# A graph-network kernel's first stage: a ring of six buffers in place of five, and the order of a slot's stores and the next load

## What was changed

The rings of `nodes_in` get six buffers in place of five, except `centred`, the input of the edge part's transposes, which gets three; ScalarE now waits for the transposes of three chunks back before it writes `centred`. SyncE's turn of slot n first stores slot n's results and then waits for the landing of slot n - 1's stores and loads `x`, now for slot n + 5. POOL's own code is unchanged: it still runs four chunks ahead in its loop, with the ring's size in its wait. The loops are unrolled by six in place of five.

```diff
--- before.py
+++ after.py
@@ -47,7 +47,7 @@
 
 
 NC = 10
-NB = 5
+NB = 6
 NB_OUT = 10
 NCHUNKS = N // (P * NC)
 TAIL = N - NCHUNKS * P * NC
@@ -56,7 +56,6 @@
 assert SRC_BUFS == 4 and ECHUNKS % SRC_BUFS == 0 and NGROUPS == 4
 
 assert 0 < T - NCHUNKS * NC <= NGROUP
-assert ((NCHUNKS - 2) // NB * NB + 2 + NB) * NC <= T + 2 * EC
 
 XT = D + HEADS
 XD = D + HEADS
@@ -126,6 +125,7 @@
 
 
 LAG = 3
+assert ((NCHUNKS - 2) // NB * NB + 2 - LAG + NB) * NC <= T + 2 * EC
 
 
 class Slot:
@@ -609,7 +609,7 @@
     src_rows = [m.sb(f"src_rows{i}", [P, NC, XT]) for i in range(NB)]
     pair_rows = [m.sb(f"pair_rows{i}", [P, NC, PAIR]) for i in range(NB)]
     dst_rows = [m.sb(f"dst_rows{i}", [P, NC, XD]) for i in range(NB)]
-    centred = [m.sb(f"centred{i}", [P, NC, D]) for i in range(NB)]
+    centred = [m.sb(f"centred{i}", [P, NC, D]) for i in range(NB // 2)]
     dst_at = [m.sb(f"in_dst_at{i}", [P, NC], I32) for i in range(NB)]
     turned = [m.sb(f"turned{i}", [P, NGROUP, P]) for i in range(2)]
     e_turned = [m.sb(f"e_turned{i}", [P, NGROUP, P]) for i in range(2)]
@@ -666,13 +666,7 @@
     with nc.Block(no_gpsimd_drain=True) as block:
         @block.sync
         def _(sp):
-            def body(now, _1, _2, _3, coming):
-                if coming and coming.node:
-                    ch = coming.node
-
-                    wait_apart(sp, k.sp_past, src_stored[ch.buf], 16 * ch.turn)
-                    wait_apart(sp, k.sp_past, stored[ch.buf], 16 * ch.turn)
-                    sp.dma_start(pair_rows[ch.buf][0:ch.parts, 0:ch.tiles, 0:D], ch.rows(x, slice(0, D))).then_inc(x_in[ch.buf], 16)
+            def body(now, _1, _2, _3, _4, coming):
                 if now and now.node:
                     ch = now.node
                     part = (slice(0, ch.parts), slice(0, ch.tiles))
@@ -684,10 +678,16 @@
                     wait_apart(sp, k.sp_past, e_kept, ch.c + 1)
                     sp.dma_start(by_dst[:, bass.ds(ch.c * NC, columns(ch)), :],
                                  dst_rows[ch.buf][:, 0:columns(ch), :]).then_inc(e_stored[ch.buf], 16)
+                if coming and coming.node:
+                    ch = coming.node
+
+                    wait_apart(sp, k.sp_past, src_stored[ch.buf], 16 * ch.turn)
+                    wait_apart(sp, k.sp_past, stored[ch.buf], 16 * ch.turn)
+                    sp.dma_start(pair_rows[ch.buf][0:ch.parts, 0:ch.tiles, 0:D], ch.rows(x, slice(0, D))).then_inc(x_in[ch.buf], 16)
 
             for sem in spent:
                 sp.sem_clear(sem)
-            lagged_chunks(sp, body, lead=4)
+            lagged_chunks(sp, body, lead=5)
             for h in range(-(-EC // NC)):
                 wait_apart(sp, k.sp_past, e_stored[h], 16)
             sp.dma_start(first.dst[0][:, :, :], by_dst[:, 0:EC, :]).then_inc(first.streamed[0], 16)
@@ -925,7 +925,7 @@
                 if edge and g < edge.groups():
                     j0, n = edge_group(edge, g)
                     for j in range(j0, j0 + n):
-                        ins = act.activation(centred[edge.buf][:, j, :], dst_rows[edge.buf][:, j, 0:D], ACT.Relu,
+                        ins = act.activation(centred[edge.buf % (NB // 2)][:, j, :], dst_rows[edge.buf][:, j, 0:D], ACT.Relu,
                                              bias=s[:, 8, NC + j:NC + j + 1])
                     ins.then_inc(e_norm_done, 1)
 
@@ -934,7 +934,7 @@
                     act.wait_ge(biased, next_.n + 1)
 
                     if next_.edge:
-                        wait_past(act, e_turn_done, groups_until(next_.edge.c - NB))
+                        wait_past(act, e_turn_done, groups_until(next_.edge.c - NB // 2))
                 for g in range(NGROUPS):
                     if now:
                         turn(now, g)
@@ -971,7 +971,7 @@
                     pe.wait_ge(e_norm_done, q + 1)
                     wait_past(pe, e_turn_kept, q)
                     for i in range(n):
-                        ins = pe.transpose(ps_e[:, i * D:(i + 1) * D], centred[edge.buf][:, j + i, :], k.ident[:, :])
+                        ins = pe.transpose(ps_e[:, i * D:(i + 1) * D], centred[edge.buf % (NB // 2)][:, j + i, :], k.ident[:, :])
                     ins.then_inc(e_turn_done, 1)
 
             def multiply(slot, g):
```

## The computation

```python
def reference(x, src, dst, ...):
    edge_index = jnp.stack([src, dst])
    h = jnp.maximum(_layernorm(x), 0.0)
    x = x + _L0_gnn_ref(h, edge_index, ...)   # attention: needs xt[src], alpha_src[src], alpha_dst[dst]
    h = jnp.maximum(_layernorm(x), 0.0)
    x = x + _L1_gnn_ref(h, edge_index, ...)   # masked messages
    return x

# in _L0_gnn_ref
    xt = (x @ W.T + bias).reshape(n, H, C)
    alpha_src = jnp.sum(xt * a_src, axis=-1)
    alpha_dst = jnp.sum(xt * a_dst, axis=-1)
    alpha = leaky_relu(alpha_src[row] + alpha_dst[col], 0.2)
    # softmax over the edges of one col; out = segment_sum(xt[row] * alpha, col)
```

## Where the time went without the edit

| | |
|---|---|
| time, median of 3 runs | 3119.2 us (3116.59 to 3124.67) |
| the profiled execution's own time | 3122.65 us |
| its span in the trace | 3120.9 us |
| POOL busy | 2166.0 us, 69% |
| VectorE (DVE) busy | 1942.1 us, 62% |
| TensorE (PE) busy | 1297.3 us, 42% |
| ScalarE (ACT) busy | 1195.2 us, 38% |
| mean granted TensorE clock | 0.675 of full speed |

### Its profile

The page is one execution under the profiler, slowest core; times in us unless marked ns, Lnnn a source line. Parts: engine busy times, 40 slices in busy tenths (PEclk is TensorE's granted clock), DMA queues, the critical chain, the costliest instruction groups (busy, mean ns, idle before and its releaser), DMA issues. The chain is left out here.

```text
span 3120.9 us, 35990 instructions
## 1 busy us (share of the span) xinstructions
PE 1297.3 (42%) x8254; PEld 1190.2 (38%) x8254; DVE 1942.1 (62%) x5782; ACT 1195.2 (38%) x2708; POOL 2166.0 (69%) x1973
## 2 busy tenths in 40 slices
PE   5777777412122221222234343344334433430766
PEld 5777777412111211122234333233333323320655
DVE  7666667687777767676757454445444443530999
ACT  5766666434333433333322211121122112111887
POOL 6776667677777777777778888888888888874000
PEclk9888878556555655556566666666566656665999
DMA  7888887534434443444333333333334444424996
GB/s 231 312 287 283 287 279 276 179 132 163 137 131 134 166 132 130 131 142 147 107 95 60 62 61 62 63 61 61 62 61 73 80 81 79 81 35 92 294 335 211
DMA packets 332502, 452.00 MB, mean 145 GB/s; under 512 B 43206, under 2 KB 272128, under 8 KB 327390
## 3 DMA queue, kind: packets, MB, share of 16 engines
q1 hardware_dynamic: 216542, 312.63, 29.2%
q0 software_dynamic: 113088, 137.57, 21.9%
q10 hardware_dynamic: 2752, 0.60, 0.1%
HBM read 209.19 MB, written 261.01 MB: 151 GB/s over the span
## 5 line engine op out<-in xcount | busy, mean ns | idle before, releaser
L1518 POOL DMA_INDIRECT sums<-me_out,me_to x392 | 634.2, 1618 | 150.4 <-issue 110.3
L705 POOL DMA_INDIRECT dst_rows<-in_x_dram,in_dst_at x392 | 373.2, 952 | 171.2 <-issue 113.9
L1510 POOL DMA_INDIRECT me_prod<-node_pairs,me_at x392 | 389.8, 995 | 121.5 <-issue 118.5
L1114 POOL DMA_INDIRECT node_pairs<-at_out,put_at x392 | 388.1, 990 | 119.4 <-issue 119.1
L282 POOL DMA_INDIRECT at_src<-by_src,src_at x392 | 374.7, 956 | 134.8 <-issue 118.5
L1400 PE MATMUL at_ps_t<-ident,at_h 128*128 128x128 f32 x392 | 102.0, 404 | 758.8 <-ACT at_h L1373 666.4
L1400 PEld LDWEIGHTS at_ps_t<-ident,at_h 128*128 128x128 f32 x392 | 72.1, 212 | 775.1 <-ACT at_h L1373 774.7
L1726 PE MATMUL me_ps_q<-w_dst,me_turned 128*128 128x128 f32 x784 | 141.7, 345 | 362.6 <-DVE me_prod L1641 362.6
L1582 DVE SCALAR_TENSOR_TENSOR me_same<-me_ps_r,me_keys,upto 128x128 f32<-128x128 f32 x392 | 115.3, 348 | 270.3 <-PE me_ps_r L1702 270.3
L1726 PEld LDWEIGHTS me_ps_q<-w_dst,me_turned 128*128 128x128 f32 x784 | 130.6, 254 | 372.4 <-issue 367.2
L1737 PE MATMUL me_ps_v<-me_msg,me_same 128*128 128x130 f32 x784 | 172.2, 351 | 202.4 <-DVE me_msg L1654 202.4
(11 more groups left out here) (258 smaller groups left out, 4567.5 us busy)
## 6 DMA issues: line engine op xcount, KB each, us to landing
node_pairs<-pair_rows SPq DMA_DIRECT2D x39, 1300.0 KB, 7.6
at_dst<-by_dst SPq DMA_DIRECT2D x28, 924.0 KB, 8.5
by_src<-src_rows SPq DMA_DIRECT2D x39, 660.0 KB, 4.7
by_dst<-dst_rows SPq DMA_DIRECT2D x39, 660.0 KB, 8.7
sums<-blank SPq DMA_DIRECT2D x28, 910.0 KB, 6.4
no_total<-sums SPq DMA_DIRECT2D x39, 650.0 KB, 7.1
h_rev<-at_h SPq DMA_DIRECT2D x28, 896.0 KB, 3.8
me_h<-h_rev SPq DMA_DIRECT2D x196, 128.0 KB, 2.1
```

What stands on the lines that cost most here:

```text
L705: pool.indirect_dma_start(dst_rows[coming.buf][:, j, 0:D], None, x[:, :], bass.IndirectOffsetOnAxis(dst_at[coming.buf][:, j:j + 1], 0)).th ...
L1114: pool.indirect_dma_start(pairs[:, :], bass.IndirectOffsetOnAxis(put_at[b][:, j:j + 1], 0), out_rows[b][:, j, :], None, bounds_check=N - 1 ...
L1510: pool.indirect_dma_start(prod[b][:, j, :], None, halves[:, :], bass.IndirectOffsetOnAxis(at_in[b][:, j:j + 1], 0)).then_inc(picked[b], 16)
L1518: pool.indirect_dma_start(sums[:, :], bass.IndirectOffsetOnAxis(at_out[b][:, i:i + 1], 0), out[b][:, i, :], None, compute_op=ALU.add).then ...
```

## On the chip

The kernel now needs 1.3% less time.

The changed kernel took 3077.97 us (median of 4, 3076.18 to 3082.91) against 3120.24 us for the kernel before: a ratio of 0.987, 95% interval 0.9855 to 0.9885. That is 42 us less between the medians and some 41 us less by the ratio. The forecast was 3083 us. The profiled execution took 3076.18 us, the shortest of the four, with a span of 3074.4 us against 3120.9; the one profiled before took 3122.65 us. So the two traces lie 46.5 us apart, somewhat more than the medians.

What follows compares the result with a forecast made beforehand. POOL's gathers were taken to bound the stretch changed; 43 us of removable waits, less 4 us left and 3 us at the joint, gave 36 us: 3119 - 36 = 3083 us, range 3066 to 3108.

Steps and rivals of the forecast that it cites:

- 4 us of waits left: POOL's gathers, first stage: of some 43 us of waits for by_dst stores that can go, 4 us were taken to remain.
- 3 us at the joint to the attention stage: After the last gather, POOL's 15.7 us wait for by_src was to grow by 3 us, as it needs the last slot.
- The cause: POOL's gathers, first stage: a sixth buffer gives 12.4 us more slack, more than the longest wait for by_dst stores, 7.7 us.
- That the gain is kept behind the stage: Attention: the gain is kept, since 119.1 of 119.4 us of POOL's idle time before the scatters is gaps between transfers.
- The removed wait: POOL's 47.9 us waiting for by_dst stores, less about 5 us of ordinary gaps: some 43 us can go, 4 us stay.
- The order of the stores: SyncE, first stage: stores no longer queue behind the wait for the oldest stores' landing; no size given.
- Why five were too few: First stage, 60 to 600 us: in a short ring POOL (47.9 us) and VectorE (31.4 us) at times starve each other.
- The other side: Denser stores and loads lengthen landings, slowing gathers or slots 0.5 us in each of 40 slots: 3139 us; slower had 0.04.

## Looking back

### Why the prediction was right, and which of its terms were off

The change gives POOL, which issues indirect row gathers in slots of ten, rings of six buffers in place of five in the first stage. It also puts a slot's stores ahead of SyncE's wait for the preceding slot's landing. The forecast was 36 us faster, 3083 us; measured were 3078 against 3120 us, ratio 0.987 (0.9855 to 0.9885). The mechanism was the forecast one, and both sizes that the forecast took off the gain, 4 us of waits left and 3 us at the joint to the attention stage, were too cautious.

- **The cause.** The gain is POOL's slack against the stores of by_dst, which write out the gathered rows with their scores. POOL refills a buffer only when the store out of it has landed; with the sixth buffer that store is one slot, 12.4 us, older, while the longest wait was 7.7 us. POOL's idle time there fell from 47.9 to 3.0 us. With six buffers, but POOL made to wait for the store of five chunks back, the kernel took 3104.4 us; with six buffers and SyncE's order, waits and loads as before, it took 3079.0 us. So the slack is what counts, and some 26 of 41 us hang on that one wait alone.
- **That the gain is kept behind the stage.** The forecast let all of it pass into the next stage, and this held: the first stage's last gather starts 42.2 us earlier, and the last scatter of the messages stage 45.6 us earlier. POOL issues indirect transfers almost without pause from stage to stage, so its lead isn't eaten (before the attention stage's scatters 119.1 of 119.4 us of its idle time are gaps between transfers).
- **The removed wait, forecast as 43 - 4 = 39 us.** The 43 us are the 47.9 us less the ordinary gaps between transfers, and 4 us of waits were to remain. POOL's idle time before its gathers fell by 42.9 us (171.2 to 128.3); the 4 us of remaining waits were not there, as only gaps of 0.3 us are left.
- **The joint to attention.** After its last gather of the first stage POOL waits for the last store of by_src. The forecast let this wait grow by 3 us; it shrank from 15.7 to 12.0 us. The last of those stores is issued at 511.5 us in place of 557.8, 46.3 us earlier, more than the 42.2 us of the gathers: the slots came closer behind them. With six buffers and the old order the wait was 15.0 and 15.8 us in two kernels' traces, so it hardly moved, and its shortening goes with the new order; with the slot loop written out in the changed kernel it was 19.2 us, in an execution 7 us longer than that kernel's median, so it varies for other reasons too. In the traces these two sizes, 4 us of waits and 6.7 us at the joint, bring the forecast's 36 us to the 46.5 us between the two spans. Some 5 us of that belong to the two executions profiled; by the ratio it is 41 us.
- **The order of the stores** was counted with the benefits, in no number. It has none that the times show, though it shortens the wait at the joint by 3 to 6 us in the traces of the kernels that loop: with five buffers and the new order the kernel took 3116.7 us, ratio 0.9994 (0.998 to 1.0007), and with six and the old order 3077.5 us, against 3118.4 us for the kernel before on the same chip. With five buffers the stores-first order made VectorE wait 22.5 us for loads of x where it saved 24 us of waits for gathers.
- **Why five were too few.** The prediction said only that a short ring lets each side starve the other. The runs showed what starts it: VectorE stood about 8.4 us at the head of a slot in each turn of the loop of five slots, part of it before and part in the middle of ten equal instructions with no semaphore between them, and 35 of POOL's 47.9 us follow those four moments. With the loop written out and five buffers kept, VectorE's stretches were gone, POOL's wait was 20.4 us, and the kernel took 3099.7 us in place of 3122.5, ratio 0.9939 (0.9917 to 0.9961). So the loop's turns stand behind more than half of the wait, and a ring short even without them behind the rest. That it is code being loaded is what the placing says and not something that a row names. The Trainium skill says in "Runtime: NRT & Kernel Launch", section "Instruction fetch mechanics": "Branching breaks sequential prefetch." By that rule a branch back to code outside the engine's current window stalls and straight code need not; the traces agree, with 8 stretches, 33.6 us, in the looped kernel and none at those instructions in the one written out. Why a second stretch follows six instructions behind the first, away from any branch, is open.
- **What stays open.** With POOL held to five but all else changed, 14 us of gain remain. Three turns of the loop in place of four, one stretch of VectorE at each in place of two (13.1 us in all in place of 33.6), six buffers for the other engines' tiles, and loads of x a slot earlier are all in that kernel; they weren't separated. The ring and the turns overlap: the loop written out is worth some 20 us with five buffers and nothing with six.
- **The other side.** The forecast's way to a loss was that denser transfers land later. The median landing of the by_dst stores went from 8.7 to 9.5 us, and the DMA engines' busy share from 0.81 to 0.93 between 200 and 350 us. The ring's 12.4 us more cover that, as POOL's wait of 3.0 us shows.

### What to carry to other kernels

Compare a ring's slack with the worst disturbance in its loop and not only with the mean pace: two engines that wait for each other in turn, while neither is busy all the time, are the sign of a ring that is too short. Waits on one side alone are not: in the changed kernel with its slot loop written out, VectorE waited 33.8 us for gathers and POOL 2.7 us for stores, and the gathers ended as early. Then look at what happened one ring's length earlier; a loop that branches back can stop an engine for several microseconds in each turn. A deeper ring covers that and straight code avoids it, and the two gains don't add up. When a change has several parts, hold one wait to its old distance in the new kernel: it costs one line and shows how much of the gain hangs on it.

### What the runs showed of the hardware

A turn of the loop of five slots cost VectorE two stretches of 3.3 to 5.1 us while the DMA engines were about 80% busy. In the changed kernel, whose loop has other code in it, a turn cost VectorE one stretch, 3.0 to 5.0 us, and ScalarE two: 4.03, 4.76 and 5.39 us before L906, and 4.45, 2.26 and 4.02 us before L922. So the number of stretches and the engine that has them change with the code, and not only with the number of turns.

TensorE's granted clock was higher in the changed kernel, where its work lies denser. Stretches of the kernel before and then of the changed one (PE, PEld, DVE, ACT and POOL busy, granted clock, DMA share, GB/s):

```profile
200.00:350.00 150.00, 115.26 (x837) 112.17 (x836) 97.14 (x435) 102.49 (x306) 102.60 (x108) 0.81 0.81 287
350.00:500.00 150.00, 118.80 (x859) 115.78 (x859) 98.78 (x447) 104.76 (x311) 99.79 (x106) 0.80 0.80 283
```

```profile
200.00:350.00 150.00, 124.42 (x942) 119.84 (x941) 107.54 (x489) 114.56 (x341) 113.72 (x120) 0.86 0.93 317
350.00:500.00 150.00, 122.00 (x961) 117.98 (x960) 113.19 (x506) 113.99 (x341) 113.73 (x120) 0.90 0.90 313
```

From 350 to 500 us the granted clock is a mean of 0.90 of 2.4 GHz in place of 0.80, with 961 matmuls in place of 859 for 3.2 us more of busy time. That shorter pauses raised it is likely but not shown. The gain doesn't need it everywhere: with six buffers and SyncE's turn as before, the clock from 200 to 350 us was 0.80, and POOL was as busy there (113.62 us) and the kernel as fast (3079.0 us):

```profile
200.00:350.00 150.00, 127.34 (x897) 124.07 (x896) 102.95 (x464) 110.45 (x328) 113.62 (x120) 0.80 0.86 304
```
